# First head projected from the first batch's norm on; other norms joined; context products and key rotation placed behind the first head

## The diff under test

The weights of head 0 and the biases are loaded earlier, the transposed context later and to another place. VectorE norms batch 0 by itself and batches 1 to 3 together, with one power. TensorE starts head 0 once batch 0 is turned, and turns batches 1, 2 and 3 behind its tiles 0, 1 and 2; ScalarE and GpSimd split each batch in between. VectorE rotates the keys between the tiles of head 0. The products kvT and kv stand behind head 0 and the beta products, and head 1's first scores wait for them. GpSimd splits the weights of head 1 before it adds ob_row to X.

```diff
@@ -272,15 +272,15 @@
         ctx_tok = work[:, 3 * T:3 * T + NT * XC].rearrange("p (t c) -> p t c", t=NT)
-        ctxT = work[0:XC, 2 * T:3 * T]
+        ctxT = HN[0:XC, 0:NT // 2, :].rearrange("p t d -> p (t d)")
         wk_T = sb("wk_T", [XC, XC])
         kv = sb("kv", [P, NT, XC])
-        cos_k = work[:, 0:2 * XC].rearrange("p (t c) -> p t c", t=TB)
-        sin_k = work[:, 2 * XC:4 * XC].rearrange("p (t c) -> p t c", t=TB)
-        rot_k = work[:, 4 * XC:4 * XC + NT * XC].rearrange("p (t c) -> p t c", t=NT)
+        cos_k = work[:, 3 * T + 8 * XC:3 * T + 10 * XC].rearrange("p (t c) -> p t c", t=TB)
+        sin_k = work[:, 3 * T + 10 * XC:3 * T + 12 * XC].rearrange("p (t c) -> p t c", t=TB)
+        rot_k = work[:, 7 * T:7 * T + NT * XC].rearrange("p (t c) -> p t c", t=NT)
         lat2 = work[:, 5 * T:6 * T].rearrange("p (t c) -> p t c", t=NT)
@@ -468,6 +468,7 @@
         ld_cx = sem("ld_cx")
+        ld_k = sem("ld_k")
         ld_2 = sem("ld_2")
@@ -576,17 +577,18 @@
                     sp.dma_start(ident[:, :], a["ident"]).then_inc(ld_c, 16)
-            sp.dma_start(w_first, a["w_head"][0]).then_inc(ld_w, 16)
-            for dst, src in ((ctxT, "ctxT"), (wk_T[:, :], "wk_T"), (bk_col[:, :], "bk"), (ctx_tok, "ctx"),
-                             (cos_k, "cos_k"), (sin_k, "sin_k")):
+                    sp.dma_start(w_first, a["w_head"][0]).then_inc(ld_w, 16)
+            for j in range(2):
+                sp.dma_start(qkv_b[:, j], a["qkv_b"][j].partition_broadcast(P)).then_inc(ld_b[j], 16)
+            for dst, src in ((ctx_tok, "ctx"), (cos_k, "cos_k"), (sin_k, "sin_k"), (wk_T[:, :], "wk_T"), (bk_col[:, :], "bk")):
                 sp.dma_start(dst, a[src]).then_inc(ld_cx, 16)
                 sp.dma_start(dst[:, :], a[src].partition_broadcast(P)).then_inc(ld_1, 16)
-            for j in range(2):
-                sp.dma_start(qkv_b[:, j], a["qkv_b"][j].partition_broadcast(P)).then_inc(ld_b[j], 16)
+            sp.wait_ge(ln_tr, 2)
+            sp.dma_start(ctxT, a["ctxT"]).then_inc(ld_k, 16)
             sp.wait_ge(ln_tr, B)
@@ -649,28 +651,30 @@
-            for b in range(B):
-                ln_power(0, b)
-                if b == 2:
-                    weights_lo(0, 0, w_first)
-            for b in range(B):
+            def input_lo(b):
                 pool.wait_ge(h_hi, b + 1)
+            ln_power(0, 0)
+            weights_lo(0, 0, w_first)
+            input_lo(0)
+            pool.wait_ge(ln_ve, B)
+            nc.gpsimd.tensor_tensor(ln_r[:, TB:NT], ln_var[:, TB:NT], half[:, TB:NT], ALU.pow).then_inc(ln_pw, B - 1)
+            for b in range(1, B):
+                input_lo(b)
+            def norm_power(h):
+                pool.wait_ge(ss_read, h + 1)
+                nc.gpsimd.tensor_tensor(norm[:, 1, :], norm[:, 0, :], half[:, :], ALU.pow).then_inc(ss_pow, 1)
+            weights_lo(1, 1, w_new)
             pool.wait_ge(ln_h, B)
                                     ALU.add).then_inc(x_bias, 1)
-            def norm_power(h):
-                pool.wait_ge(ss_read, h + 1)
-                nc.gpsimd.tensor_tensor(norm[:, 1, :], norm[:, 0, :], half[:, :], ALU.pow).then_inc(ss_pow, 1)
-            weights_lo(1, 1, w_new)
             norm_power(0)
@@ -838,27 +842,52 @@
-            for b in range(B):
+            def first_stats(b):
                 v.wait_ge(ld_x[b], 16)
-                ln_rows(0, b)
-            v.wait_ge(ld_cx, 16 * 7)
-            v.wait_ge(kvn_mm, 1)
-            nc.vector.tensor_tensor(kv[:, :, :], bank[3][:, :].rearrange("p (t c) -> p t c", t=NT),
-                                    bk_row[:, :].unsqueeze(1).broadcast_to([P, NT, XC]), ALU.add).then_inc(kvn_ok, 1)
-            hf = XC // 2
-            for b in range(B):
+                for t in range(TB * b, TB * b + TB):
+                    ins = nc.vector.bn_stats(ln_stat[:, t, :], X[:, t, :])
+                return ins
+            v.wait_ge(ld_x[0], 16)
+            ln_stats(0, 0)
+            first_stats(1)
+            ln_apply(0, 0)
+            first_stats(2)
+            link(first_stats(3))
+            for t in range(TB, NT):
+                ins = nc.vector.bn_aggr(ln_mv[:, t, :], ln_stat[:, t, :])
+            link(ins)
+            rest = slice(TB, NT)
+            nc.vector.tensor_scalar(ln_var[:, rest], ln_mv[:, rest, 1], LN_EPS, None, ALU.add).then_inc(ln_ve, B - 1)
+            v.wait_ge(ln_pw, B)
+            link(nc.vector.scalar_tensor_tensor(out=ln_t[:, rest], in0=ln_r[:, rest], scalar=-0.5, in1=ln_r[:, rest],
+                                                op0=ALU.mult, op1=ALU.mult))
+            link(nc.vector.tensor_tensor(ln_t[:, rest], ln_t[:, rest], ln_var[:, rest], ALU.mult))
+            link(nc.vector.scalar_tensor_tensor(out=ln_rstd[:, rest], in0=ln_t[:, rest], scalar=1.5, in1=ln_r[:, rest],
+                                                op0=ALU.add, op1=ALU.mult))
+            for t in range(TB, NT):
+                ins = nc.vector.tensor_scalar(HN[:, t:t + 1, :], X[:, t:t + 1, :], ln_mv[:, t, 0:1], ln_rstd[:, t:t + 1],
+                                              ALU.subtract, ALU.mult)
+                if t % TB == TB - 1:
+                    ins.then_inc(ln_h, 1)
+            def rotate_keys(b):
+                hf = XC // 2
+                if b == 0:
+                    v.wait_ge(ld_cx, 16 * 6)
                 two = slice(TB * b, TB * b + TB)
                 nc.vector.tensor_tensor(rot_k[:, two, hf:XC], ctx_tok[:, two, 0:hf], sin_k[:, :, hf:XC], ALU.mult)
-                ins = nc.vector.tensor_tensor(lat[:, two, :], ctx_tok[:, two, :], cos_k, ALU.mult)
-            link(ins)
-            link(nc.vector.tensor_tensor(lat[:, :, :], lat[:, :, :], rot_k, ALU.add))
-            for j in range(2):
-                ins = nc.vector.tensor_copy(lat2[:, :, j * XC:j * XC + XC], lat[:, :, :])
-            ins.then_inc(lat_ok, 1)
-            v.wait_ge(ld_1, 16 * 4)
+                link(nc.vector.tensor_tensor(lat[:, two, :], ctx_tok[:, two, :], cos_k, ALU.mult))
+            def join_keys():
+                link(nc.vector.tensor_tensor(lat[:, :, :], lat[:, :, :], rot_k, ALU.add))
+                for j in range(2):
+                    ins = nc.vector.tensor_copy(lat2[:, :, j * XC:j * XC + XC], lat[:, :, :])
+                ins.then_inc(lat_ok, 1)
@@ -920,6 +949,10 @@
                     take_tile(h, j, t, after, pairs)
+                    if not after and 2 <= t < 2 + B:
+                        rotate_keys(t - 2)
+                    if not after and t == 2 + B:
+                        join_keys()
                     if after and t == 0:
@@ -933,9 +966,9 @@
+            v.wait_ge(ld_1, 16 * 4)
             z, m, u, w, lw, c = [bt[:, n, :] for n in range(6)]
             v.wait_ge(bt_mm, 1)
-            v.wait_ge(ld_1, 16 * 4)
             link(nc.vector.tensor_tensor(z.rearrange("p (t h) -> p t h", t=NT), PRB.rearrange("p (t h) -> p t h", t=NT),
@@ -952,6 +985,10 @@
             link(nc.vector.tensor_tensor(beta[:, :, :].rearrange("p t h -> p (t h)"), c, lw, ALU.add))
+            v.wait_ge(kvn_mm, 1)
+            nc.vector.tensor_tensor(kv[:, :, :], bank[5][:, :].rearrange("p (t c) -> p t c", t=NT),
+                                    bk_row[:, :].unsqueeze(1).broadcast_to([P, NT, XC]), ALU.add).then_inc(kvn_ok, 1)
@@ -1355,19 +1392,14 @@
-            for b in range(B):
-                if b == 1:
-                    weights_hi(0, 0, False, w_first)
-                if b == 2:
-                    act.wait_ge(ld_cx, 16 * 7)
-                    for n in range(2):
-                        act.wait_ge(kvt_mm, n + 1)
-                        nc.scalar.activation(kvT[:, 512 * n:512 * n + 512], bank[n][0:XC, :], ACT.Identity,
-                                             bias=bk_col[:, :]).then_inc(kvt_ok, 1)
+            def input_columns(b):
                 ln_columns(0, b, bank[6 + b % 2])
                 act.wait_ge(ln_ht, b + 1)
                 nc.scalar.copy(H_hi[:, :, b * S:b * S + S], HT[:, :, b * S:b * S + S]).then_inc(h_hi, 1)
+            weights_hi(0, 0, False, w_first)
+            input_columns(0)
@@ -1399,6 +1431,8 @@
                                          scale=0.5).then_inc(tanh_done, 1)
+                    if not after and t + 1 < B:
+                        input_columns(t + 1)
                     if t:
@@ -1420,6 +1454,11 @@
             nc.scalar.activation(lw, w, ACT.Ln).then_inc(bt_ln, 1)
+            act.wait_ge(ld_cx, 16 * 6)
+            for n in range(2):
+                act.wait_ge(kvt_mm, n + 1)
+                nc.scalar.activation(kvT[:, 512 * n:512 * n + 512], bank[(7, 4)[n]][0:XC, :], ACT.Identity,
+                                     bias=bk_col[:, :]).then_inc(kvt_ok, 1)
@@ -1729,18 +1768,7 @@
             pe.wait_ge(ld_c, 16)
-            for b in range(B):
-                ln_turn(0, b, bank[6 + b % 2])
-                if b == 1:
-                    pe.wait_ge(ld_cx, 16 * 7)
-                    for n in range(2):
```

(23 more changed lines are left out.)

## The computation

```python
# layer 0, attention
hs = _layernorm(x)                                   # 4 x 256 x 256
q, k, v, og = hs @ q_w.T + q_b, hs @ k_w.T + k_b, hs @ v_w.T + v_b, hs @ og_w.T
beta = softplus(hs @ b_w.T + b_b)
# per head, chunks of 64: (qn kn^T * mask) (beta v) * silu(og), then @ o_w.T + o_b
# layer 0, cross attention (later)
kv = ctx @ W_k.T + b_k                               # kept as kv and as its transpose kvT
# layer 1, cross attention (much later)
lat = ctx * cos + rotate_half(ctx) * sin             # kept as lat and as its transpose latT
```

## Where the time went without the edit

| what | value |
| --- | --- |
| time, median of 3 runs (lowest, highest) | 986.8 us (984.75, 986.9) |
| the profiled execution: time, span | 985.93 us, 984.1 us |
| TensorE busy, share of the span | 920.6 us, 94% |
| VectorE, ScalarE, GpSimd busy | 630.6, 517.9, 406.9 us |
| chain that ended last | TensorE 73%, VectorE 15%, ScalarE 6%, GpSimd 3%, issue 3% |
| TensorE busy in 0 to 10, 10 to 20, 20 to 30, 30 to 40 us | 1.09, 8.52, 8.13, 7.23 us |
| one batch turned by TensorE (four transposes) | 1.1 us |

### One profiled run, no edit

The page is one execution under the profiler, slowest core; times in us unless marked ns, Lnnn a source line. Parts: engine busy times, 40 slices in busy tenths (PEclk is TensorE's granted clock), DMA queues, the critical chain, the costliest instruction groups (busy, mean ns, idle before and its releaser), DMA issues.

```text
span 984.1 us, 17193 instructions
## 1 busy us (share of the span) xinstructions
PE 920.6 (94%) x5572; PEld 740.1 (75%) x5572; DVE 630.6 (64%) x1723; ACT 517.9 (53%) x1746; POOL 406.9 (41%) x353
## 2 busy tenths in 40 slices
PE   5899999999999899999799998699999999889998
PEld 3777887887888788878666665477777767779998
DVE  6566666667666427543266676676667663489997
ACT  3465565565565202223477886166666664345664
POOL 4333233233232101000245577466666653346664
PEclk9899999999999999979999999899999999979999
DMA  5301011011010500331000000000020110000000
GB/s 135 122 30 52 29 37 51 29 37 51 29 38 0 200 1 1 148 131 33 1 1 1 1 1 1 1 1 1 1 86 2 43 44 1 1 1 12 12 6 15
DMA packets 12280, 34.14 MB, mean 35 GB/s; under 512 B 2680, under 2 KB 7800, under 8 KB 11200
## 3 DMA queue, kind: packets, MB, share of 16 engines
q1 hardware_dynamic: 12224, 33.42, 9.8%
HBM read 32.36 MB, written 1.05 MB: 34 GB/s over the span
## 4 chain that ended last, share of the span: by engine, by line
PE 73%; DVE 15%; ACT 6%; POOL 3%; issue 3%; DVEq 0%; DMA 0%; ACTq 0%; POOLq 0%
PE bank L1756 11%; PE bank L2249 6%; PE bank L2155 6%; PE bank L1869 6%; PE bank L2190 4%; PE bank L2311 3%; PE bank L1779 3%; PE bank L1767 3%; PE bank L2214 3%; PE bank L2225 3%; PE bank L2203 3%; PE bank L1791 3%; PE bank L2235 2%; POOL work L714 2%; PE bank L1990 2%
## 5 line engine op out<-in xcount | busy, mean ns | idle before, releaser
L671 POOL TENSOR_TENSOR norm<-norm,half 128x16 f32<-128x16 f32 x16 | 46.4, 2901 | 214.4 <-DVE norm L867 214.4
L911 DVE TENSOR_TENSOR work<-bank,work 128x256 f32<-128x256 f32 x128 | 54.1, 423 | 95.4 <-ACT work L1400 86.8
L1756 PE MATMUL bank<-W_hi,H_hi 128*128 128x512 f32 x256 | 111.7, 436 | 0.8 <-issue 0.8
L1756 PE MATMUL bank<-W_hi,H_lo 128*128 128x512 f32 x256 | 102.4, 400 | 0.0
L1756 PE MATMUL bank<-W_lo,H_hi 128*128 128x512 f32 x256 | 101.8, 398 | 0.0
L1400 ACT ACTIVATE work<-bank 128x128 f32<-128x128 f32 x128 | 35.5, 277 | 116.9 <-PE bank L1756 116.8
L752 POOL TENSOR_TENSOR work<-work,l_rc 128x512 f32<-128x512 f32 x64 | 65.2, 1039 | 67.2 <-DVE l_rc L1189 67.2
L782 POOL TENSOR_TENSOR U_lo<-big,U_hi 128x256 fp32r<-128x256 f32 x96 | 70.2, 752 | 37.6 <-ACT U_hi L1669 37.6
L1624 ACT ACTIVATE work<-bank,l_nm 128x256 f32<-128x256 f32 x128 | 59.2, 475 | 49.5 <-DVE l_nm L1183 49.2
L714 POOL TENSOR_TENSOR work<-work,a_rc 128x512 f32<-128x512 f32 x64 | 65.3, 1042 | 47.0 <-DVE a_rc L1122 46.7
L1378 ACT ACTIVATE sq_out<-work 128x128 f32<-128x128 f32 x256 | 76.4, 303 | 9.0 <-DVE work L912 8.9
(11 more groups left out here) (237 smaller groups left out, 2604.4 us busy)
## 6 DMA issues: line engine op xcount, KB each, us to landing
HN<-in_w_head SPq DMA_DIRECT2D x15, 512.0 KB, 3.2
work<-in_qkv_b SPq DMA_DIRECT2D x16, 192.0 KB, 3.0
o_w<-in_o_w SPq DMA_DIRECT2D x1, 2048.0 KB, 7.9
big<-in_wq SPq DMA_DIRECT2D x1, 2048.0 KB, 12.1
o_w<-in_wo_T SPq DMA_DIRECT2D x1, 2048.0 KB, 16.9
big<-in_e_gu SPq DMA_DIRECT2D x1, 2048.0 KB, 7.3
work<-in_wkc SPq DMA_DIRECT2D x1, 1536.0 KB, 8.6
big<-in_qr_T SPq DMA_DIRECT2D x1, 1536.0 KB, 6.7
```

The costliest lines, as they stand in the source:

```text
L911: nc.vector.tensor_tensor(qk_tok[:, t % 4, :], PJ[t % 3][:, 0:2 * D0], qkv_b[:, j, 0:2 * D0], ALU.add)
L1756: ins = mm(PJ[t % 3][:, :], x_part[:, k, cols], w_part[:, j, k, :], start=(k == 0 and m == 0), stop=(k == KT - 1 and m == 2))
```

## Expected

TensorE was taken to bound the kernel (920.6 of 984.1 us busy). Head 1 beginning 1.5 us later, against some 2 us saved by the beta chain, gave about -0.5 us: 986.0 us predicted, range 981.0 to 990.5 us.

## On the chip

Change in run time: +0.6%.

The changed kernel takes 992.45 us (median of 4 runs, 991.65 to 993.03), the kernel before 986.62 us beside it: a ratio of 1.006 with a 95% interval of 1.0041 to 1.0079, so 5.8 us slower. The profiled execution took 992.51 us with a span of 990.7 us, 6.6 us more than the 984.1 us before.

The account below looks back on a forecast made before the run.

Parts of the forecast that it names:

- Head 0 begins at about 13.5 us, 9.7 us earlier: Kernel start: head 0 begins once batch 0 is turned and split and its weights have landed, about 13.5 instead of 23.21 us.
- ScalarE waits for head 1's weights, TensorE idles 5 us: Head 0, tile 1: ScalarE must split weights whose load starts about 22.5 us and takes 3.2 us; idle time 5 us.
- The addition falls beside the joining of the keys, and the transposes of the keys wait for it; head 0 ends near 38.5 us: End of head 0: GpSimd's 4.74 us addition meets the joining of the keys and delays their transposes; end near 38.5 us.
- The forecast's other terms: Head 0: start 13.5 us, old length 19.7, less the 3.4 us VectorE wait, plus three 1.1 us turns and 5 us idle.
- Key turns and beta products take 4.4 us as before: Behind head 0: key turns and beta products keep their old time of 4.4 us (42.93 to 47.29 us).
- The context products take 5 to 7.3 us: Between the heads: the two groups of context products, 3.67 us each before, move behind head 0 and take 5 to 7.3 us.
- Head 1 begins at about 49 us: Start of head 1, taken as what counts since nothing later changes: about 49 us, 1.5 us later than before.
- The beta chain, now covered, gives back 2 us: Start of head 1: the beta chain runs beside the context products, taking some 2 us out of head 1's first waits.

## Review

### Why the prediction was wrong

The prediction was 986.0 us, no measurable change, in a range of 981.0 to 990.5 us. The kernel took 992.45 us, 5.8 us (0.6%) more than before and outside the range.

The main cause: VectorE's key rotation, now placed between the tiles of head 0, was held up behind two GpSimd operations, and with it the reading of the projected tiles. Two operations of 128x64, 0.22 us each when undisturbed, took 2.15 and 4.58 us beside GpSimd's split of head 1's weights (2.36 us) and its addition of ob_row to X (4.55 us). With the rotation alone moved to an idle stretch of VectorE the kernel took 987.9 us, 0.19% over the kernel before in place of 0.6%, and the first output product of layer 0, a mark behind all its heads and 7.4 us late in the changed kernel, was 1.5 us late. With the addition alone cut to one channel, which leaves most of it out, the second operation took 0.24 us and the kernel 988.3 us, 0.32% over the kernel before.

Step by step:

- **Head 0 begins at about 13.5 us, 9.7 us earlier.** Right in kind, 2.0 us short: it began at 15.53 us. A VectorE operation of 128x2 in batch 0's norm took 2.11 us (8.26 to 10.37 us) beside GpSimd's split of the first weights (8.01 to 10.35 us), and batch 0 was ready that much later. The prediction priced no such meeting there.
- **ScalarE waits for head 1's weights, TensorE idles 5 us.** The wait came, at 4.44 us. But taking it away gave little back: with ScalarE's split of these weights alone moved to tile 4 the wait went, another of 5.81 us stood before the key transposes, where the rotation now met the addition, and the kernel took 990.4 us, still 0.56% slower than before.
- **The addition falls beside the joining of the keys, and the transposes of the keys wait for it; head 0 ends near 38.5 us.** This step failed. The addition met the rotation behind tile 3, in the middle of the head. The readings of tiles 4 and 5 stood behind it in VectorE's order, TensorE waited 3.72 us for them, and tile 7 then ran at a granted clock of 0.50 (1.2 GHz). Head 0 ended at 43.48 us, 5.0 us later than forecast: 2.0 us from the start above, and 3.0 us net from head 0 itself, which held 9.0 us of waits (4.44, 3.72 and 0.85 us, the last for GpSimd's split of batch 1) where the forecast had 5.4. The forecast's other terms (13.5 + 19.7 - 3.4 + 3.3 + 5) add up to 38.1 us, so of the addition's 4.74 us only 0.4 us stood in it, placed at the end, and nothing of the 2.36 us operation ahead of it.
- **Key turns and beta products take 4.4 us as before.** They took 5.5 us, with the key turns at the low clock (1.91 us where they had taken 1.03).
- **The context products take 5 to 7.3 us.** 7.1 us. The faster end of this range, 5 us, stands in no row (the kernel before shows 3.67 us a group, 7.3 us in all) and did not occur in any kernel: in front of head 0 or behind it, the two groups took 3.59 to 3.67 us each.
- **Head 1 begins at about 49 us.** It began at 56.14 us. The four terms above make up the difference: 2.0 + 3.0 + 1.1 + 1.0 = 7.1 us.
- **The beta chain, now covered, gives back 2 us.** Right in kind: head 1 began 8.9 us late, the output products 7.4 us late, so 1.4 us came back (8.85 - 7.42). From head 1 to that mark it took 288.15 to 288.59 us in four of the five kernels with the products behind head 0, and 289.7 us in the three with them in front; the one with only the weights' split moved took 289.9 us, against the pattern.

Two small slips stand in the forecast's sums: 49 us is 1.7 and not 1.5 us later than 47.29, and 986.8 less 0.5 is 986.3 and not 986.0 us. Neither bears on the outcome.

Why the earlier head 0 brings nothing even without the waits: with rotation and weights both moved the kernel took 986.4 us, level with the kernel before (ratio 1.0008, 0.9988 to 1.0027). Before the change the context products lay in front of head 0, where batch 3's norm was not ready until 21.15 us in any case; behind head 0 all 7.1 us of them stand on TensorE's path. Nor does the clock come back during them: in that kernel it fell during the beta products (0.56 over 40 to 43 us) and was 0.50 from 43 to 52 us, through the products and into head 1. With the products in front it also fell behind the beta products (0.54 over 43 to 46 us), but was back at 1.00 over 46 to 49 us. With the products put back in front of head 0 as well, head 1 began at 42.50 us and not at 49.60, and the kernel took 984.0 us, 0.9977 of the kernel before (0.996 to 0.9994). With the products put back alone, both waits in place, the time did not move (992.5 us), and the mark stood only 2.4 us earlier, against 6.0 us once the waits are gone. The traces show where most of that differs. Counted from the turn of batch 0, the products in front made head 0 end 4.4 us later with the waits in place and 2.0 us later without them; without them, and with the products in front, the granted clock was 1.00 from 31 us to the end of head 0, where it had been 0.58 over 31 to 34 us with the products behind. From there to head 1 they saved 8.2 to 8.3 us both times. A further 1.0 us of the 6.0 stood there before the products, as batch 0 was turned that much earlier.

The Trainium skill has the rule for the collision, on the page "SBUF — State Buffer", section "Who interferes with whom": a VectorE instruction with two SBUF inputs contends with a GpSimd instruction that reads SBUF, and the one that comes second waits for the whole of the other. The traces agree: the two rotation operations have both inputs in SBUF and ended within 0.1 us of GpSimd's operations, at 33.2 and 37.7 us. The prediction reckoned with such a meeting for the joining of the keys alone; by that rule the rotation between the tiles was as exposed.

The kernel before had shown the price already. There VectorE's two copies that end the key rotation took 6.10 us beside GpSimd's 4.74 us addition, and 0.76 us undisturbed in the changed kernel, and TensorE's wait of 3.43 us in the old head 0 stood behind them. So the change did not take away the delay; it moved it to another place of the head.

```profile
25.36 6.10 DVE L859 COPY work<-lat 128x512 f32<-128x512 f32 x2
```

### What to carry to other kernels

VectorE work that has its inputs in SBUF and can meet a long GpSimd operation should not stand ahead of work that feeds TensorE: a 0.2 us operation took 4.6 us here, and everything behind it in order waited too. When filler work is spread between the steps of a pipeline, lay the other engines' long operations on the same time axis and ask which step each will meet, not only where the last one ends. And before moving work off the start of a kernel, ask whether it was on the path there: the context products were hidden in front of head 0, and stood on the path for 7.1 us behind it.

### What the runs showed of the hardware

- The matmuls of the context products contract over 64 rows. TensorE was busy without a gap through them, and its granted clock was still 0.50 to 0.51 (1.2 GHz): 49.0 to 56.1 us in the changed kernel, 43 to 49 us with rotation and weights moved. Head 1 behind them began at the low level in both (mean 0.58 over 3.9 us, and 0.50 over 49 to 52 us). Whether the 64 rows are the reason was not tested, nor whether the low clock makes the products slower.
- The granted clock recorded at the start of a trace does not fit the matmuls. It reads 1.00 over 16 to 19 us of the changed kernel, although the 512-column matmuls of tile 0 (15.53 to 18.22 us) follow each other every 0.43 us, as they do later at 0.50, and every 0.23 us at 1.00; the kernel before shows the same up to 26.8 us.
- The beta products, 32 matmuls of 16 columns, took 3.64 to 3.91 us in five of the eight kernels, 4.59 and 5.17 us in two where the clock fell during them, and 6.85 us behind a wait of 5.81 us, at a granted clock of 0.50 throughout. So a long wait of TensorE was paid again in the work behind it.
- The size of the VectorE operation does not matter for the delay. One of 128x2 took 2.11 us beside a GpSimd operation of 2.34 us, one of 128x64 took 4.58 us beside one of 4.55 us; each ended within 0.1 us of GpSimd's. A second SBUF input is not needed for it: of the two copies of 128x512 in the kernel before, with one input each, the second took 4.79 us beside GpSimd's 4.74 us. And GpSimd can be the one held up: where VectorE's short rotation operations were under way first, at 22.27 us of the kernel before, they took 0.22 to 0.30 us each and GpSimd's split of a batch 2.51 us, and 1.26 us elsewhere. Operations with one input in PSUM, as the readings of tiles before the change at 33.86 us (0.42 us) beside GpSimd's split of 33.73 to 36.12 us, were not held up.
- From run to run a kernel's time varies by several us: 986.12 to 990.52 us with the rotation moved, 979.31 to 987.09 us for the fastest kernel. The traces show variation on both sides of the mark: behind it the stretch took 645.2 to 650.1 us in the eight kernels, whose code there is the same, and batch 0 was turned between 10.86 and 11.83 us in the seven with the new norms. So a mark inside the trace and the median of the times are read together.
